# Language quarters between two mixes, both projections in one run, and a reordered launch

## The chip, the cores and the metric

The kernel runs on one core of a Trainium2 chip. The metric is the device time of one execution in microseconds; before the change the median of three runs is 516.37 us (514.84 to 516.96).

## The reference

128 graphs of 64 nodes with 512 features pass two layers, each added to its input and normalised by rows. The first mixes the nodes by the squared adjacency; the second is an attention whose weights come from a cosine similarity ("language") and a distance ("gravity").

```python
x = _layernorm(x + einsum('bnf,nm->bmf', x, adj * adj) + bias)
z_l = h @ W_lang.T; z_g = h @ W_grav.T; v = h @ W_V.T        # h is x of the line above
zn  = z_l / max(norm(z_l), EPS)
A_l = max(zn @ zn.T, 0) * not_eye
d2  = max(sq + sq.T - 2 * z_g @ z_g.T, 0)                    # sq: squared row norms of z_g
A_g = exp(-d2 / (2 * sigma**2)) * not_eye
K   = w_l * row_stochastic(A_l * adj) + (1 - w_l) * row_stochastic(A_g * adj)
out = layernorm(h + (K @ v) @ W_O.T)
```

## The kernel before

**Tiling.** The 128 graphs are cut into 16 groups of eight (512 rows of h, four pairs of two graphs). A 32-bit operand of a product is replaced by a high and a low 16-bit part, so most products come in threes (high by high, high by low, low by high). The gram of a weight (`W.T W`, 512 x 512) is symmetric, so of each only the lower triangle `l_lang`, `l_grav` is kept, with half of its diagonal: `p = l h` then gives `h.T p` as half of a sum that is made symmetric later. `M = W_V.T W_O.T` stands for both value weights.

**Units.** A projection has eight units: 0 to 3 are the four column blocks of language, 4 to 7 those of gravity. Unit c has the off-diagonal blocks below it, nine, six, three and no products of 128 x 128 x 512 (`project`, L492 to L528), and the 128 x 128 diagonal block, of which the lower triangle is done as three 64 x 64 quarters, the diagonal ones in part from both sides (`diagonal_blocks`, L530 to L559). Four quarters run at a time in the four corners of the array; to fill all corners, halves of h and l are also kept turned onto the other 64 partitions (`ht_turn`, `l_turn`), which SP copies by DMA.

**Order on TensorE (PE)**, per group g (`iteration`, L705 to L756), while the next group's front part is prepared: first half of the next group's mix (`mix`, four products at a time with 64 rows), language units 0, 1, 2, language quarters, second half of the mix, gravity units 4, 5, 6, two transposes of the attention of the group before (`kernel_t`), gravity quarters, attention of the group before, values 0, gram, values 1 to 3, spread. Order is that of the program; engines meet only at semaphores.

**Banks.** PSUM has eight banks: two `front` (mix, later attention), three `proj`, `ps_t`, `ps_v`, `ps_k`. Units 0, 1, 2, 3 use proj0, proj1, proj2, ps_t; units 4 to 7 use ps_k, proj0, proj1, proj2. A bank is written again when ScalarE has copied its high part (`p_high` L833, `u_high` for values) and VectorE (DVE) has subtracted it for the low part (`p_low` L1123, `u_low` L1113).

**DVE**, per group: `u_low` of the last value block; `add_bias` (L1071) twice, which empties the front banks of the first mix half into y; row statistics; the small chain of the attention of the group before (`gravities` L1173 to `row_factors` L1198); two `norm_rows`; `scale_rows`, `sum_sides` (this makes `ks_sb`, L1207); `p_low` 0, 1, 2; `add_bias`; `p_low` 3; `add_bias`; and so on with `kt_low`, gravity's four `p_low`, residuals, value blocks, similarities.

**SP** issues all DMAs in one order (L428 to L433): eight transposes of the next group's h (`transposes` L364), the copy of its rows into `h` (`keep_rows` L375, one DMA, which must land before y is written again), four turning copies (`turn` L390), the store of an older group, the load of a later x. GpSimd makes `h_lo` and `x_lo` and the powers.

**Launch** (from L770): gram of W_lang, first half of the first mix, transposes of W_O, second half, gram of W_grav, the four blocks of M, then the iterations. ScalarE copies the language gram out, DVE the gravity gram; ScalarE squares x for its norm and then sums the squares of the gravity gram.

Of the kernel before, what the change touches and what calls it, by code (L numbers as in the profile page):

```python
# [23 lines left out]
F16 = mybir.dt.float16  # L24
# [5 lines left out]
P = 128  # L30
# [28 lines left out]
def resnorm_graph_kernel(nc, x, adj, bias, w_lang, w_grav, w_v, w_o, gate, log_sigma, out):  # L59
# [20 lines left out]
    with ctx:  # L80
# [18 lines left out]
        ht_hi = [sb(f"ht_hi{i}", [P, DC, ROWS], F16) for i in range(2)]  # L99
        ht_lo = [sb(f"ht_lo{i}", [P, DC, ROWS], F16) for i in range(2)]  # L100
        ht_turn = sb("ht_turn", [P, 2, DC - 1, ROWS], F16)
# [51 lines left out]
        l_hi = {s: sb(f"l_{s}_hi", [P, NBLK, P], F16) for s in ("lang", "grav")}  # L153
        l_lo = {s: sb(f"l_{s}_lo", [P, NBLK, P], F16) for s in ("lang", "grav")}
        l_turn = sb("l_turn", [P, 2, 2, DC - 1, P], F16)
# [52 lines left out]
        last_ku_bank = [*front, ps_k, proj[0]]  # L208
        unit_bank = [*proj, ps_t, ps_k, *proj]
        value_bank = [ps_k, *proj]  # L210
        opening_value_bank = [ps_v, *proj]
        x_norm_start, x_norm_bank = ps_v[:, XN:XN + 1], front[0][:, 0:1]
        weight_bank = [*proj, ps_t]

# [13 lines left out]
        g_copied = sem("g_copied")  # L228
# [37 lines left out]
        h_kept = sem("h_kept")  # L266
# [5 lines left out]
        proj_done = sem("proj_done")  # L272
        phi_ready = sem("phi_ready")
# [72 lines left out]
        def _(sp):  # L346
# [17 lines left out]
            def transposes(g):  # L364

                for n, p in enumerate(MIXED):
                    if n == 2 and g is groups[1]:
                        keep_rows(g)
# [6 lines left out]
            def keep_rows(g):  # L375

                sp.wait_ge(h_ready, g.count(4, 4))
                if g is not groups[1]:
                    sp.wait_ge(sum_ready, g.prev().prev().count(4, 4))
                sp.dma_start(h[g.parity][:, :, :], y[:, :, :]).then_inc(h_kept, 16)  # L380

            def turn_weights():

                for side, s in enumerate(("lang", "grav")):
                    for part, (l, ready) in enumerate(((l_hi, wt_hi), (l_lo, wt_lo))):
                        sp.wait_ge(ready, 1 + side)
                        sp.dma_start(l_turn[L, side, part, 0:2, :], l[s][GR, 0:3:2, :]).then_inc(l_turned[side], 16)
                        sp.dma_start(l_turn[GR, side, part, :, :], l[s][L, 1:4, :]).then_inc(l_turned[side], 16)

            def turn(g):  # L390
# [3 lines left out]
                for part, (part_t, loaded) in enumerate(((ht_hi, ht_hi_loaded), (ht_lo, ht_lo_loaded))):  # L394
                    sp.wait_ge(loaded[g.parity], g.half * 64 + 64)
# [1303 lines left out]
```

## Time and profile before

| | before |
|---|---|
| median of three runs | 516.37 us |
| profiled execution, its own time | 517.51 us |
| its span | 515.7 us |
| PE busy | 502.5 us (97%), 5858 products |
| PE weight loads | 268.9 us (52%) |
| VectorE (DVE) busy | 425.8 us (83%) |
| ScalarE (ACT) busy | 408.2 us (79%) |
| GpSimd (POOL) busy | 256.5 us (50%) |
| chain that ended last | PE 84%, DMA 5%, DVE 4%, SP's queue 3%, ACT 2% |
| mean granted clock of PE | 0.996 |

The span is the profiled execution from its first to its last instruction; the execution's own time has 1.8 us around it. Products on PE are pipelined: one of 512 columns is shown 0.38 us long although the next starts earlier, so steps are read from start to start. On the other engines, too, an instruction's end can lie a little behind the start of the next.

### The profile page before, as it was taken

Reading aid. Unit: us, or ns where it says so; the run is one execution under the profiler, and the core shown is the slowest. Engines: PE = TensorE matmul, PEld = TensorE weight load, DVE = VectorE, ACT = ScalarE, POOL = GpSimd, SP = SyncE. Lnnn points to the kernel's source line nnn. Section 1 sums busy time; section 2 is a strip of 40 time slices with the busy share of each in tenths; the row PEclk is TensorE's granted clock in tenths of the full one; section 3 lists DMA queues with packets and bytes.
Section 4 is the critical chain, followed back from the end, with each engine's and each line's share of the span. In section 5 each row is a group of like instructions: output and inputs, shape, how many; then the busy total and the mean of one; then the engine's idle time right before and its main releaser. Section 6 shows DMA issues by size and latency. Waiting matters only on the chain.

```text
span 515.7 us, 15646 instructions
## 1 busy us (share of the span) xinstructions
PE 502.5 (97%) x5858; PEld 268.9 (52%) x5858; DVE 425.8 (83%) x1006; ACT 408.2 (79%) x844; POOL 256.5 (50%) x344
## 2 busy tenths in 40 slices
PE   9999899999999999999999999999999999999993
PEld 7544454645464544646464645546464645545461
DVE  1667879797898989798998989798988989797585
ACT  0668867878989898989889898889889886947536
POOL 1336365655474655555464655654564746435021
PEclk9999999999999999999999999999999999999998
DMA  8996275593766758574756658675757563646304
GB/s 221 307 155 152 65 176 99 154 196 79 244 117 205 145 168 203 167 189 129 204 105 215 136 174 188 173 193 143 200 106 222 117 202 78 168 124 140 117 3 163
DMA packets 99884, 81.77 MB, mean 159 GB/s; under 512 B 72976, under 2 KB 77328, under 8 KB 97936
## 3 DMA queue, kind: packets, MB, share of 16 engines
q1 hardware_dynamic: 99856, 81.39, 62.7%
q8 instruction: 18, 0.29, 0.2%
q14 instruction: 10, 0.08, 0.1%
HBM read 21.27 MB, written 16.78 MB: 74 GB/s over the span
## 4 chain that ended last, share of the span: by engine, by line
PE 84%; DMA 5%; DVE 4%; SPq 3%; ACT 2%; issue 1%; POOL 1%; POOLq 0%; ACTq 0%; DVEq 0%
PE proj L575 23%; PE proj L527 17%; PE ps_t L597 8%; PE ps_k L575 7%; PE proj L539 6%; PE ps_k L527 6%; DMA x_in<-in_x 5%; PE front L478 4%; PE ps_k L539 4%; PE ps_t L539 2%; PE ps_t L677 2%; PE front L677 2%; PE proj L798 1%; PE ps_v L641 1%; DVE p_lo L1125 1%
## 5 line engine op out<-in xcount | busy, mean ns | idle before, releaser
L1535 POOL TENSOR_TENSOR x_lo<-x_in,x_hi 128x512 f16<-128x512 f32 x60 | 71.1, 1188 | 51.5 <-DVE ks_sb L1209 38.2
L1540 POOL TENSOR_TENSOR h_lo<-y,h_hi 128x512 f16<-128x512 f32 x60 | 69.6, 1180 | 48.5 <-ACT h_hi L831 48.5
L575 PE MATMUL proj<-m_hi,ht_hi 128*64 128x512 f16 x384 | 73.9, 379 | 0.0
L575 PE MATMUL proj<-m_hi,ht_lo 128*64 128x512 f16 x384 | 73.8, 379 | 0.0
L575 PE MATMUL proj<-m_lo,ht_hi 128*64 128x512 f16 x384 | 73.8, 379 | 0.0
L539 PE MATMUL proj<-ht_turn,l_turn 64*64 64x512 f16 x432 | 68.1, 379 | 0.0
L837 ACT ACTIVATE p_hi<-proj 128x512 f16<-128x512 f32 x96 | 51.5, 594 | 18.1 <-PE proj L539 18.1
L1125 DVE TENSOR_TENSOR p_lo<-proj,p_hi 128x512 f16<-128x512 f32 x96 | 60.1, 681 | 4.0 <-ACT p_hi L837 3.7
L597 PE MATMUL ps_t<-p_hi,ht_hi 128*64 128x128 f16 x512 | 43.9, 219 | 3.0 <-DVE p_lo L1125 2.8
L890 ACT ACTIVATE o<-o,nmr,rstd 128x512 f32<-128x512 f32 x60 | 43.9, 803 | 2.4 <-POOL nmr L1561 1.7
L597 PE MATMUL ps_t<-p_lo,ht_hi 128*64 128x128 f16 x512 | 43.8, 219 | 0.0
L597 PE MATMUL ps_t<-p_hi,ht_lo 128*64 128x128 f16 x512 | 43.8, 219 | 0.0
L1078 DVE SCALAR_TENSOR_TENSOR y<-front,xinv,bias_b 128x512 f32<-128x512 f32 x60 | 43.2, 741 | 0.6 <-DMA h<-y 0.4
L885 ACT ACTIVATE o_square<-o,omean 128x512 bf16<-128x512 f32 x60 | 42.7, 717 | 0.4
L821 ACT ACTIVATE x_in<-x_in,xscale 128x512 f32<-128x512 f32 x60 | 42.8, 719 | 0.0
L816 ACT ACTIVATE x_square<-x_in 128x512 bf16<-128x512 f32 x60 | 37.3, 632 | 6.9 <-DMA x_in<-in_x 6.9
L1097 DVE BATCH_NORM_STATS2 stats<-y 128x6 f32<-128x512 f32 x64 | 42.1, 679 | 0.0
L831 ACT ACTIVATE h_hi<-y 128x512 f16<-128x512 f32 x60 | 36.1, 634 | 6.7 <-DVE y L1110 6.6
L827 ACT ACTIVATE x_hi<-x_in 128x512 f16<-128x512 f32 x60 | 37.6, 628 | 0.9
L527 PE MATMUL proj<-ht_hi,l_lang_hi 128*128 128x512 f16 x96 | 36.6, 381 | 0.0
L527 PE MATMUL proj<-ht_hi,l_lang_lo 128*128 128x512 f16 x96 | 36.4, 379 | 0.0
L527 PE MATMUL proj<-ht_lo,l_lang_hi 128*128 128x512 f16 x96 | 36.4, 379 | 0.0
(286 smaller groups left out, 1562.7 us busy)
## 6 DMA issues: line engine op xcount, KB each, us to landing
x_in<-in_x SPq DMA_DIRECT2D x32, 512.0 KB, 7.8
h<-y SPq DMA_DIRECT2D x15, 1024.0 KB, 5.1
out<-o SPq DMA_DIRECT2D x15, 1024.0 KB, 5.3
ht_turn<-ht_hi SPq DMA_DIRECT2D x16, 192.0 KB, 5.0
ht_turn<-ht_lo SPq DMA_DIRECT2D x16, 192.0 KB, 3.3
ht_turn<-ht_hi SPq DMA_DIRECT2D x16, 128.0 KB, 5.0
ht_turn<-ht_lo SPq DMA_DIRECT2D x16, 128.0 KB, 4.1
w_raw_lang<-in_L_gnn_W_lang SPq DMA_DIRECT2D x4, 256.0 KB, 3.5
```

Source lines behind the costliest of these rows:

```text
L527: pe.matmul(unit_bank[j][:, :], a[s][:, blk(k, c), :], b[g.parity][:, k, :], start=(n == 0), stop=False, skip_group_check=True)
L539: return pe.matmul(unit_bank[4 * side + c][cols, :], w, x, start=start, stop=True, skip_group_check=True)
L575: mm = pe.matmul(at[q * N:(q + 1) * N, :], a[g.parity][:, k, rows:rows + N], b[:, k, :], start=(n == 0), stop=(n == len(passes) - 1))
L597: mm = pe.matmul(ps_t[q * N:(q + 1) * N, p * P:(p + 1) * P], t[g.parity][:, c, b * N:(b + 1) * N], a[:, c, b, :, :].rearrange("p s n -> p ...
L821: act.activation(x_in[g.parity][:, p, :], x_in[g.parity][:, p, :], ACT.Copy, scale=xscale[g.parity][:, 0:1]).then_inc(xscaled_ready, 1)
L837: act.activation(p_hi[:, j % 4, :, j // 4, :], by_batch(unit_bank[j]), ACT.Copy).then_inc(phi_ready, 1)
L885: act.activation(o_square[:, p, :], o[:, p, :], ACT.Square, scale=D ** -0.5, bias=omean[:, p:p + 1], accum_out=ovar[:, p:p + 1]).then_inc( ...
L890: act.activation(o[:, p, :], o[:, p, :], ACT.Identity, scale=rstd2[:, p:p + 1], bias=nmr2[:, p:p + 1]).then_inc(out_ready, 1)
L1078: dve.scalar_tensor_tensor(out=y[:, MIXED[p], :], in0=front[p % 2][:, :], scalar=xinv[g.parity][:, 0:1], in1=bias_b[:, :], op0=ALU.mult, o ...
L1125: dve.tensor_tensor(p_lo[:, j % 4, :, j // 4, :], by_batch(unit_bank[j]), p_hi[:, j % 4, :, j // 4, :], ALU.subtract).then_inc(plo_ready, 1)
L1535: pool.tensor_tensor(x_lo[:, p, :], x_in[g.parity][:, p, :], x_hi[:, p, :], ALU.subtract).then_inc(xlo_ready, 1)
L1540: pool.tensor_tensor(h_lo[:, MIXED[n], :], rows[:, MIXED[n], :], h_hi[:, MIXED[n], :], ALU.subtract).then_inc(hlo_ready, 1)
```

## The change

In the iteration, PE does mix, language quarters, mix, units 0, 1, 2 of language and then units 6, 4, 5 of gravity; the gravity quarters stay behind the transposes. The quarters now open the language banks, in three rounds, of which the first needs no turned half; only one 64-row block of h and of l is turned, so two DMAs replace four. Units 4 to 7 use proj0, proj1, ps_k, proj2; value blocks use proj0, proj1, proj2, ps_k. DVE takes `u_low` of the last value block behind the two `add_bias`, and `p_low` 0 and the third `add_bias` ahead of `norm_rows`. SP turns before it keeps rows, and keeps them in two halves. ScalarE and GpSimd make the last quarter of x's high and low part earlier in the iteration; one square of x moves behind `p_high` 7. At the launch both mix halves follow each other into four banks, W_O's transposes come behind them in the order 2, 3, 0, 1, gravity's gram blocks 1 and 3 are copied by ScalarE, two of x's squares move to DVE, and x's norm comes one block of M later; in the opening iteration GpSimd's first `h_low` waits for `m_low`.

```diff
+        last_ku_bank = [*front, *proj[0:2]]
+        unit_bank = [*proj, ps_t, *proj[0:2], ps_k, proj[2]]
+        value_bank = [*proj, ps_k]
+        opening_value_bank = [ps_v, *proj[0:2], ps_k]
         x_norm_start, x_norm_bank = ps_v[:, XN:XN + 1], front[0][:, 0:1]
         weight_bank = [*proj, ps_t]
+        launch_front = [*front, ps_v, ps_k]
+        wo_bank = [*front, proj[2], ps_t]
+        WO_ORDER = (2, 3, 0, 1)
...
+            def keep_rows(g, half):
+
+                pairs = slice(half, PAIRS, 2)
+                sp.wait_ge(h_ready, g.count(4, 2 * half + 2))
+                if half == 0 and g is not groups[1]:
                     sp.wait_ge(sum_ready, g.prev().prev().count(4, 4))
-                sp.dma_start(h[g.parity][:, :, :], y[:, :, :]).then_inc(h_kept, 16)
+                sp.dma_start(h[g.parity][:, pairs, :], y[:, pairs, :]).then_inc(h_kept[half], 16)
...
+                sp.wait_ge(ht_hi_loaded[g.parity], g.half * 64 + 64)
+                sp.wait_ge(ht_lo_loaded[g.parity], g.half * 64 + 64)
+                sp.dma_start(ht_turn[L, :, :], ht[g.parity][GR, :, 1, :]).then_inc(ht_turned, 16)
+                sp.dma_start(ht_turn[GR, :, :], ht[g.parity][L, :, 0, :]).then_inc(ht_turned, 16)
...
                 transposes(groups[n + 1])
+                turn(groups[n + 1])
                 if n > 0:
-                    keep_rows(groups[n + 1])
-                turn(groups[n + 1])
+                    keep_rows(groups[n + 1], 0)
+                keep_rows(groups[n + 1], 1)
...
                         pe.wait_ge(wt_lo, 1 + j // 4)
                     if j < 3:
                         pe.wait_ge(m_copied, j + 1)
-                    if j == 4:
+                    if j == 6:
                         pe.wait_ge(norm_copied, 2)
-                elif j < 3:
-                    pe.wait_ge(ulo_ready, g.prev().count(4, j + 2))
-                if j > 4:
-                    pe.wait_ge(plo_ready, g.count(8, j - 4))
+                elif j == 6:
+                    pe.wait_ge(ulo_ready, g.prev().count(4, 4))
+                if j in (4, 5):
+                    pe.wait_ge(plo_ready, g.count(8, j - 3))
+                opens = first or j >= 4
                 passes = [(k, a, b) for k in range(c + 1, DC)
                           for a, b in ((l_hi, ht_hi), (l_hi, ht_lo), (l_lo, ht_hi))]
                 for n, (k, a, b) in enumerate(passes):
-                    if n == len(passes) - 1 and j == 2:
-                        pe.wait_ge(ht_turned, g.count(64, 64))
-                        if first:
-                            pe.wait_ge(l_turned[0], 64)
-                            pe.wait_ge(m_copied, DC)
-                        else:
-                            pe.wait_ge(t_ready, g.prev().count(1, 1))
...
                         if first:
-                            pe.wait_ge(l_turned[1], 64)
+                            pe.wait_ge(l_turned[1], 32)
                         if before:
                             pe.wait_ge(ks_ready, before.count(1, 1))
-                    pe.matmul(unit_bank[j][:, :], a[s][:, blk(k, c), :], b[g.parity][:, k, :],
-                              start=(n == 0), stop=False, skip_group_check=True)
-
...
+            def opening_waits(g):
+
+                pe.wait_ge(ht_hi_loaded[g.parity], g.half * 64 + 64)
+                pe.wait_ge(ht_lo_loaded[g.parity], g.half * 64 + 64)
+                pe.wait_ge(ulo_ready, g.prev().count(4, 3))
+                pe.wait_ge(t_ready, g.prev().count(1, 1))
+                pe.sem_inc(banks_clear, 1)
+
+            def diagonal_blocks(g, side, attended=None, nxt=None, opens=False):
...
+                    opening_waits(g)
                 for n, (w, x) in enumerate(products):
-                    quarter(0, L, L, w, x)
-                    quarter(1, GR, GR, w, x)
-                    quarter(1, GR, L, w, x, turned=0)
-                    quarter(0, L, GR, w, x, turned=0)
+                    quarter(2, L, L, w, x, start=(opens and n == 0))
+                    quarter(3, GR, GR, w, x, start=(n == 0))
+                    quarter(0, GR, L, w, x, start=(opens and n == 0))
+                    mm = quarter(1, L, GR, w, x, start=(opens and n == 0))
+                mm.then_inc(quarters_done, 1)
+                if opens:
+                    pe.wait_ge(ht_turned, g.count(32, 32))
+                    pe.sem_inc(turned_clear, 1)
                 for n, (w, x) in enumerate(products):
-                    quarter(0, L, L, w, x, turned=0)
-                    quarter(3, GR, GR, w, x, start=(n == 0))
-                    quarter(1, GR, L, w, x)
-                    mm = quarter(2, L, GR, w, x, turned=1)
-                mm.then_inc(proj_done, 2)
+                    quarter(1, L, L, w, x, start=(opens and n == 0))
+                    quarter(0, GR, GR, w, x, start=(opens and n == 0))
+                    quarter(0, GR, L, w, x, turned=True)
+                    mm = quarter(1, L, GR, w, x, turned=True)
+                if not opens:
+                    mm.then_inc(proj_done, 2)
+                pe.wait_ge(quarters_done, g.count(2, side + 1))
+                pe.sem_inc(quarters_clear, 1)
                 for n, (w, x) in enumerate(products):
                     if attended and n == len(products) - 1:
                         attend_waits(g, attended, nxt)
                     quarter(3, L, L, w, x, start=(n == 0))
-                    quarter(3, GR, GR, w, x, turned=2)
-                    quarter(2, GR, L, w, x, turned=1)
-                    mm = quarter(2, L, GR, w, x)
-                mm.then_inc(proj_done, 2)
+                    quarter(2, GR, GR, w, x, start=(opens and n == 0))
+                    quarter(2, GR, L, w, x)
+                    mm = quarter(3, L, GR, w, x)
+                if not opens:
+                    mm.then_inc(proj_done, 2)
 
...
                     mix(nxt, 0)
+                if not first:
+                    diagonal_blocks(g, 0, opens=True)
+                    if has_next:
+                        mix_waits(nxt, 1)
+                        pe.sem_inc(mix_clear, 1)
+                        mix(nxt, 1)
                 project(g, 0, first)
                 if first:
...
                     pe.matmul(ps_k[:, 2:2 + DC], ones[:, :], ssq[:, 2:2 + DC], start=True, stop=True).then_inc(norm_done, 1)
                 project(g, 1, first)
                 project(g, 2, first, mixed=nxt)
-                diagonal_blocks(g, 0)
                 if first:
+                    diagonal_blocks(g, 0)
                     pe.wait_ge(xsum_ready, 2)
                     pe.wait_ge(xbase_ready, 1)
                     x_norm(split, x_norm_start)
-                if has_next:
                     mix(nxt, 1)
+                project(g, 6, first)
                 project(g, 4, first)
-                project(g, 5, first)
-                project(g, 6, first, before=before)
+                project(g, 5, first, before=before)
                 if has_prev:
                     kernel_t(before)
                 diagonal_blocks(g, 1, before, nxt)
...
                 kt_high(before)
                 if has_split:
                     x_high(split, 2)
-                p_high(g, 4, False)
-                if has_square:
-                    x_squares(third, 0)
-                p_high(g, 5, False)
-                p_high(g, 6, False)
-                p_high(g, 7, False)
+                for j in range(4, 8):
+                    p_high(g, j, False)
...
                 if has_next:
                     if has_square:
+                        x_squares(third, 0)
                         x_squares(third, 1)
                         x_squares(third, 2)
                         x_squares(third, 3)
@@ -986,6 +1019,8 @@
                     if has_split:
                         x_scaled(split, 3)
                     h_high(nxt, 3)
+                    if has_split:
+                        x_high(split, 3)
...
+            pe.wait_ge(factors_ready, 1)
+            mix(Group(0, 0), 1, first=True, banks=launch_front[2:])
 
             pe.wait_ge(o_moved, 16)
...
-                x_squares(Group(0, 1), p, first=True)
-            act.wait_ge(g_copied, DC)
+            for k in (1, 3):
+                act.wait_ge(gw_done, DC + k + 1)
+                act.activation(l_f32["grav"][:, blk(k, 0) * P:(blk(k, 0) + k) * P], weight_bank[k][:, 0:k * P], ACT.Copy)
+                for q in range(2):
+                    factor = half_of[:, 2 * (k // 2) + q:2 * (k // 2) + q + 1]
+                    copy = act.activation(l_f32["grav"][:, blk(k, k) * P + q * N:blk(k, k) * P + (q + 1) * N],
...
+                                          weight_bank[k][:, k * P + q * N:k * P + (q + 1) * N], ACT.Copy, scale=factor)
+                copy.then_inc(g_copied[k], 1)
+            for k in range(DC):
+                act.wait_ge(g_copied[k], 1)
             act.activation(square[1][:, 0:NBLK * P], l_f32["grav"][:, :], ACT.Square,
                            accum_out=ssq[:, 1:2]).then_inc(sq_summed, 1)
+            for p in range(2):
+                x_squares(Group(0, 1), p, first=True)
             for s_n, s in enumerate(("lang", "grav")):
...
                 if has_next:
                     add_bias(nxt, 0)
                     add_bias(nxt, 1)
+                    u_low(before, 3)
                     row_stats(nxt, 0)
                     row_stats(nxt, 1)
                     row_moments(nxt, 0)
+                else:
+                    u_low(before, 3)
                 gravities(before)
                 row_sums(before)
                 scaled_sums(before)
@@ -1358,15 +1404,15 @@
                 inverse_sums(before)
                 row_factors(before)
                 if has_next:
+                    add_bias(nxt, 2)
+                p_low(g, 0)
+                if has_next:
                     norm_rows(nxt, 0)
                     norm_rows(nxt, 1)
                 scale_rows(before)
                 sum_sides(before)
-                p_low(g, 0)
                 p_low(g, 1)
                 p_low(g, 2)
-                if has_next:
-                    add_bias(nxt, 2)
                 p_low(g, 3)
                 if has_next:
...
+            dve.wait_ge(x_loaded[1], 32)
+            for p in range(2, PAIRS):
+                dve.scalar_tensor_tensor(out=x_square[:, p, :], in0=x_in[1][:, p, :], scalar=1.0, in1=x_in[1][:, p, :],
+                                         op0=ALU.mult, op1=ALU.mult, accum_out=xssq[:, p:p + 1]).then_inc(xssq_ready, 1)
...
+                pool.wait_ge(wt_lo, 2 + DC)
...
                     x_scale(third)
                     x_back(third)
-                ln2(before)
                 if has_split:
                     x_low(split, 3)
+                ln2(before)
```

## Rows read from the trace of the kernel before

**Rows 1.** The view by stretches: length, busy time (instructions) by engine, clock, DMA share, GB/s.
```profile
core 0: us, PE busy (x) PEld busy (x) DVE busy (x) ACT busy (x) POOL busy (x), PEclk, DMA share, GB/s
...
sum 114.79, PE 114.79 PEld 60.76 DVE 101.81 ACT 100.53 POOL 64.18; mean PE 28.70 PEld 15.19 DVE 25.45 ACT 25.13 POOL 16.05
...
218.23:228.05 9.82, 9.82 (x82) 4.37 (x81) 9.51 (x23) 8.86 (x15) 4.09 (x7) 1.00 0.66 193
```

**Rows 2.** PE's waits, whole span: who waited for whom, total, times, longest.
```profile
PE ps_t L597 <- DVE p_lo L1125: 2.8, 2, 1.8
...
PE ps_k L804 <- ACT p_lo L1047: 0.8, 1, 0.8
```

**Rows 3.** PE in order of time: start, length, line, product (start to start counts).
```profile
218.03 0.38 PE L478 MATMUL front<-x_lo,wmix_hi 64*64 64x512 f16 x2
218.34 0.39 PE L527 MATMUL proj<-ht_hi,l_lang_hi 128*128 128x512 f16 x1
218.57 0.38 PE L527 MATMUL proj<-ht_lo,l_lang_hi 128*128 128x512 f16 x1
...
222.03 0.38 PE L527 MATMUL proj<-ht_hi,l_lang_lo 128*128 128x512 f16 x1
222.33 0.40 PE L539 MATMUL proj<-ht_hi,l_lang_hi 64*64 64x512 f16 x2
...
224.73 0.39 PE L478 MATMUL front<-x_lo,wmix_hi 64*64 64x512 f16 x4
225.05 0.39 PE L527 MATMUL ps_k<-ht_hi,l_grav_hi 128*128 128x512 f16 x1
...
228.95 0.38 PE L648 MATMUL ps_v<-ident,ks_sb 128*128 128x128 f32 x2
```

**Rows 4.** DVE in order of time in the same iteration.
```profile
218.23 0.68 DVE L1115 TENSOR_TENSOR uv<-proj,uv 128x512 f16<-128x512 f32 x1
218.83 1.40 DVE L1078 SCALAR_TENSOR_TENSOR y<-front,xinv,bias_b 128x512 f32<-128x512 f32 x2
...
225.25 0.42 DVE L1209 TENSOR_TENSOR ks_sb<-c_sb 128x256 f32<-128x256 f32 x1
225.60 1.88 DVE L1125 TENSOR_TENSOR p_lo<-proj,p_hi 128x512 f16<-128x512 f32 x3
227.39 0.74 DVE L1078 SCALAR_TENSOR_TENSOR y<-front,xinv,bias_b 128x512 f32<-128x512 f32 x1
228.05 0.68 DVE L1125 TENSOR_TENSOR p_lo<-ps_t,p_hi 128x512 f16<-128x512 f32 x1
```

**Rows 5.** ScalarE in the same iteration: the copies of the first two units.
```profile
223.88 1.08 ACT L837 ACTIVATE p_hi<-proj 128x512 f16<-128x512 f32 x2 [0.83 <-PE proj L539]
```

**Rows 6.** Order of time at the launch: PE to DVE, and DVE to PE.
```profile
43.68 0.39 PE L478 MATMUL front<-x_lo,wmix_hi 64*64 64x512 f16 x4
...
44.21 1.41 DVE L1078 SCALAR_TENSOR_TENSOR y<-front,xinv,bias_b 128x512 f32<-128x512 f32 x2 [0.20 <-PE front L478]
...
59.74 1.85 DVE L1125 TENSOR_TENSOR p_lo<-proj,p_hi 128x512 f16<-128x512 f32 x3
...
61.74 0.25 PE L597 MATMUL ps_t<-p_hi,ht_hi 128*64 128x128 f16 x2 [1.83 <-DVE p_lo L1125]
```

**Rows 7.** SP in order of time; then DMA issues (median us to landing) and turns' landing.
```profile
240.23 1.27 SPq L372 DMA_TRANSPOSE ht_lo<-h_lo  x1
...
242.24 0.63 SPq L396 DMA_DIRECT2D ht_turn<-ht_hi  x1
...
h<-y SPq DMA_DIRECT2D x15, 1024.0 KB, 5.1
...
ht_lo<-h_lo SPq DMA_TRANSPOSE x64, 2.5
...
DMA to landing us min/median/max: 2.4/4.2/5.3
```

**Rows 8.** ScalarE and DVE in order of time in the third iteration.
```profile
117.06 0.63 ACT L816 ACTIVATE x_square<-x_in 128x512 bf16<-128x512 f32 x1 [1.59 <-DMA x_in<-in_x]
...
118.30 1.89 DVE L1125 TENSOR_TENSOR p_lo<-proj,p_hi 128x512 f16<-128x512 f32 x3 [1.37 <-ACT p_hi L837]
```

## Prediction before the result was known

> **What bounds the kernel now.** I first read the busy time of four steady iterations [rows 1]: in 114.8 us TensorE (PE) has no gap at all, VectorE (DVE) is busy for 25.45 of every 28.70 us, ScalarE for 25.13 and GpSimd for 16.05. The period of the loop is thus the length of PE's instruction list, and DVE is the engine that has least room beside it, 3.3 us. The list of PE's waits comes next: beside the first and last microseconds of the program only 2.8 us before the gram's first product and 0.8 us at the launch stand out [rows 2]. Third, PE in order of time around the edges between its tile shapes [rows 3], where full busy time still hides something. Last, DVE and ScalarE in order of time in the same iteration [rows 4, 5], because their copies out of PSUM set when a bank may be written again. Everything below counts in the iteration whose mix ends at 218.03.
>
> **The moved quarters: what PE saves.** Products of one shape follow each other at 0.216 us (from 218.57 to 222.03 in 16 steps [rows 3]). From the 64-row mix to the 128-row projection the steps are 0.31 and 0.23 (218.03, 218.34, 218.57), so one change of shape costs 0.11 us; 222.03 to 222.33 and 224.73 to 225.05 show the same step the other way and again. Before, the iteration goes mix, projection, quarters and mix, projection, transposes, quarters; after, both mixes and the language quarters lie together and both projections follow in one run. The numbers of products are unchanged: 36 quarters a side, four at a time, so nine steps, and 18 products for each projection. Two changes of shape go, 0.22 us an iteration, in 15 iterations 3.3 us. Below this, nothing is gained if another wait swallows it.
>
> The Trainium skill, "TensorEngine Tiling (Array Packing)", Key Properties, says that a change of tiling mode, not merely of tile, drains TensorE. The trace agrees, with the 0.11 us above; by that rule alone the loop would give the 3.3 us. The same page, PSUM Bottleneck, says that tiling speeds up TensorE but not the copying out of PSUM, which may then bound. That rule speaks against this change, and by it the next paragraph's wait decides.
>
> **What DVE must now do before PE's 31st product.** The gravity units use the banks proj0 and proj1 again, now for the units with nine and six products (calls 4 and 5). Call 5 waits for the second `p_low`, the copy that empties proj1. When would PE be there? The language quarters (nine steps) and the second mix (three) end with a start at 218.03 + 12 x 0.216 = 220.62; then 220.93 and 221.16 by the two steps above; 18 products of language and 3 + 9 of gravity come first, so call 5 begins at 221.16 + 29 x 0.216 = 227.42.
>
> And DVE? It begins the new order with `add_bias`, which waits for the mix. The same pair at the launch starts 0.53 us after the start of the mix's last products (43.68 to 44.21 [rows 6]), so here at 218.56; before, `u_low` filled that gap from 218.23 [rows 4]. From `u_low` at 218.23 to the first `p_low` at 225.60 lie 7.37 us of work. All of it still comes before the second `p_low`, only `u_low` two places later. Added ahead of it are the third `add_bias` (227.39 to 228.05: 0.66) and the first `p_low` (0.60: three take 1.88, of which the last has 0.68). The second `p_low` so starts at 218.56 + 7.37 + 0.66 + 0.60 = 227.19 and ends 0.68 later [rows 4], at 227.87. From the end of such a `p_low` to PE's waiting product it takes 0.15 us (59.74 + 1.85 = 61.59 to 61.74 [rows 6]): 228.02. PE is 0.60 us late.
>
> ScalarE is not the cause: its two copies began at 223.88 [rows 5], after both units were complete; now the first unit is complete at about 222.7 and the second at 224.0, so both copies are there by 225.1. The first `p_low` ends at 225.27, and call 4, due at 221.16 + 20 x 0.216 = 225.48, sees it at 225.42: no wait, but a margin of 0.06.
>
> After call 5's six products (1.30 us) come the transposes, which started at 228.95 [rows 3]: now at 229.32, 0.37 later. Behind that point the list and its shapes are as before. What stands behind the waiting product is all of PE's iteration, and everybody waits for it; the 0.22 us saved are inside the 0.60. So each of the 14 iterations with a next group costs **+0.37 us, in all +5.2 us**. Bounds: if DVE's order ran without a late copy, -0.22; if each of my four joints (0.53, 0.66, 0.60, 0.15) is 0.1 too short, +0.77. I take +0.37, since every joint has its own row. The last iteration has no mix and no `add_bias`: -0.2.
>
> **Other waits that the change makes.** The second mix needs the front banks empty 1.94 us after the first: the two `add_bias` take 1.40 [rows 4], so end at 219.96, and with 0.15 PE could go at 220.11, before its turn at 220.19. Nothing, with 0.08 to spare; a delay there goes into the same 0.60, for DVE's chain starts at the mix whatever PE does. The turned halves are needed 0.86 us after the mix: the last transpose is issued at 240.23 and lands 2.5 us later [rows 7], the two turns take 0.63 to issue each, and the second, issued at 243.36, lands between 2.4 and 5.3 after it: 245.8 to 248.7. The next iteration wants it at 218.03 + 29.07 + 0.86 = 247.96. I take the low end, since only two small copies are under way; the top end would fit into the 0.60. On SP the row copies now stand behind the turns. The first half is issued at 243.99 and lands 2.4 to 5.1 us later (a small turn, the whole copy [rows 7]): 246.4 to 249.1; the next `add_bias` wants it at 218.56 + 29.07 = 247.63. Half the bytes, in the middle (3.7), come within 0.1 us of it. I cost it at nothing, with a top end of 1.5 us an iteration. The split wait, the `x_high` and `x_low` that move forward and `ln2` behind `x_low` lie on ScalarE and GpSimd, with 3.6 and 12.6 us free in a period [rows 1]: nothing.
>
> **Launch and the early iterations.** PE waits 0.8 us for ScalarE's sum of squares, behind four squares of x and DVE's gravity copies [rows 2]. With the copies on two engines and the squares of x behind the sum, this goes; but x's own norm now waits for two squares on DVE. I take -0.5 (between -0.8 and +0.5). In the opening PE's longest wait, 1.8 us, ends with DVE's `p_low`; GpSimd now holds back its `h_low` there, which can only shorten or shift it: -0.3 (0 to -1.8). The other 1.0 us of the 2.8 [rows 2] comes when ScalarE stands 1.59 us on x's transfer ahead of `p_high` 5 and DVE 1.37 us behind it [rows 8]; that square moves behind the four copies: -1.0.
>
> **Sum.** 5.2 - 0.2 - 0.5 - 0.3 - 1.0 = +3.2 us. Set against the profiled execution itself, 517.51 us (span 515.7) would become 520.7, and from the median of 516.37, which is 1.1 below it, 519.6.
>
> **Rivals.** (1) *DVE keeps pace*: the second `p_low` is done by 227.3 and PE meets no new wait. For it: PE has no steady wait today, and DVE is 3.3 us a period idle. Against it: that idle time lies elsewhere; of the 9.82 us from 218.23 to 228.05 DVE is busy 9.51 [rows 1], the rest being the gaps inside its chain. Then 15 x -0.22 - 1.8 = -5.1: **511.3 us, faster**. (2) *The copy of the rows comes late*: first half behind the turns, `add_bias`, second mix and DVE's whole chain behind it. It decides from a landing over 3.65 us. For it: the whole copy takes 5.1; against it: half the bytes. At a landing of 4.4 it is 0.7 us x 14 = +9.8 on top: **529 us**. (3) *Partial*: DVE is late by 0.2 to 0.3 only, which the two saved changes of shape pay for; then -1.8 to -0.5 remain: **515 us, no change**.
>
> **How the numbers follow.** Forecast 0.50 (own range 517.5 to 521.5), DVE keeps pace 0.28, late rows 0.12, partial 0.10. Less than 0.5%, 2.6 us, can't be told from no change here. Faster: 0.28 and a third of the partial cases, 0.32. Same: the rest of the partial ones and the quarter of the forecast's cases below 518.95, 0.20. Slower: 0.48. The range 511 to 523 leaves out most of the late rows and the best of the first rival.
>
> **What would show it.** In the profile after, PE should stand about 0.6 us once an iteration before a projection product into proj1, released by DVE's `p_low`; the period should be 29.07; the steps into and out of the quarters between the mixes should be 0.216. A period of 28.48 without that wait proves the first rival; a wait before the second mix, with DVE's `add_bias` idle on h<-y, the second. The 0.8 us at the launch and the 1.59 us of ScalarE should be gone. I am wrong if DVE's second `p_low` starts before 226.7 in this iteration's time.

## The result and the profile after

The changed kernel takes 527.28 us (526.65 to 528.31), the kernel before 516.37: a ratio of 1.020, with a 95% interval of 1.016 to 1.0244. The prediction said 519.6, with a range up to 523. The sign was right and the size was not. The profiled execution has a span of 524.8 us, 9.1 more than before; the medians are 10.9 apart. What follows is worked out from the two profiled executions.

The page of the changed kernel, busy time by engine and the chain that ended last:

```profile
PE 504.4 (96%) x5858; PEld 273.3 (52%) x5858; DVE 437.2 (83%) x1005; ACT 409.5 (78%) x846; POOL 258.0 (49%) x344
...
PE 52%; DVE 25%; issue 7%; DMA 7%; ACT 4%; SPq 2%; POOL 2%; DVEq 1%; POOLq 0%; ACTq 0%
```

PE has the same 5858 products. What changed hands is the chain: PE's share falls from 84% to 52%, VectorE's rises from 4% to 25%, and 7% is "issue", time in which an engine waits for nothing that the profile shows.

Waits of the changed kernel (who for whom: total, times, longest):

```profile
PE proj L533 <- DVE p_lo L1167: 6.8, 13, 1.3
PE front L487 <- DVE y L1120: 1.7, 2, 1.2
...
DVE y L1120 <- DMA h<-y: 4.7, 8, 1.8
```

The first line is the forecast wait, the one missing from [rows 2]. The other two are the row copy, which the prediction put at nothing. PE in order of time in one iteration (beside [rows 3]):

```profile
221.05 0.38 PE L487 MATMUL front<-x_lo,wmix_hi 64*64 64x512 f16 x2
...
223.61 0.41 PE L487 MATMUL front<-x_lo,wmix_hi 64*64 64x512 f16 x4
223.96 4.06 PE L533 MATMUL proj<-ht,l_lang_f 128*128 128x512 f16 x18
227.85 0.81 PE L533 MATMUL ps_k<-ht,l_grav_f 128*128 128x512 f16 x3
228.58 2.12 PE L533 MATMUL proj<-ht,l_grav_f 128*128 128x512 f16 x9
231.15 1.47 PE L533 MATMUL proj<-ht,l_grav_f 128*128 128x512 f16 x6 [0.46 <-DVE p_lo L1167]
232.46 0.38 PE L674 MATMUL ps_v<-ident,ks_sb 128*128 128x128 f32 x2
```

From the 9 products of unit 4 to the 6 of unit 5 it is 2.57 us instead of 9 x 0.216 = 1.94: PE is 0.63 late. The 0.46 in brackets is smaller because the end of a product is shown behind the start of the next. Unit 4 is late too, by 0.08: from the 3 products of unit 6 (`ps_k`) to its 9 it is 0.73 instead of 3 x 0.216 = 0.65, and the first `p_low` ends 0.06 before it. VectorE in the same iteration (beside [rows 4]):

```profile
220.97 0.40 DVE L1212 SCALAR_TENSOR_TENSOR a_sb<-s_sb,ps_v 128x256 f32<-128x256 f32 x1
221.59 1.41 DVE L1120 SCALAR_TENSOR_TENSOR y<-front,xinv,bias_b 128x512 f32<-128x512 f32 x2 [0.22 <-DMA h<-y]
...
226.91 0.17 DVE L1243 TENSOR_TENSOR cfac<-dinv,rk 128x8 f32<-128x8 f32 x1
227.18 0.75 DVE L1120 SCALAR_TENSOR_TENSOR y<-front,xinv,bias_b 128x512 f32<-128x512 f32 x1
227.84 0.68 DVE L1167 TENSOR_TENSOR p_lo<-proj,p_hi 128x512 f16<-128x512 f32 x1
...
230.41 1.28 DVE L1167 TENSOR_TENSOR p_lo<-proj,p_hi 128x512 f16<-128x512 f32 x2
```

The best measure of one iteration is the time from the mix's last products to `kernel_t`, since it is the same work in every version: 228.95 - 218.03 = 10.92 before, forecast 11.29, here 232.46 - 221.05 = 11.41. But every second steady iteration takes 11.70, and its period from spread to spread is 29.47 and not 29.2. Three periods are longer still: the second 30.79, the third 30.02, the fourteenth 30.18, against 29.07 forecast for all.

So the theory to test was: (A) VectorE's chain to the second `p_low` holds PE, as forecast; (B) something adds 0.2 in every second period; (C) the row copy is late where the transposes are late; (D) symmetric_sums, 0.69 us before, now takes 1.61 in 12 of 15 iterations, because GpSimd's `x_low` of pair 3 has moved beside it. Rivals: that VectorE as a whole has become too slow, that the copy holds every iteration, that D is the main cost.

### The profile page after: what moved, and what is told of

The parts are those of the page before. It is cut to its first block, busy times and chain, and to the rows that moved or that the text cites. A ratio compares the mean times of both kernels' runs of the same rounds, so it can differ in the third digit from the quotient of the medians.

```text
span 524.8 us, 15734 instructions
## 1 busy us (share of the span) xinstructions
PE 504.4 (96%) x5858; PEld 273.3 (52%) x5858; DVE 437.2 (83%) x1005; ACT 409.5 (78%) x846; POOL 258.0 (49%) x344
## 4 chain that ended last, share of the span: by engine, by line
PE 52%; DVE 25%; issue 7%; DMA 7%; ACT 4%; SPq 2%; POOL 2%; DVEq 1%; POOLq 0%; ACTq 0%
PE proj L601 18%; PE ps_t L623 7%; PE proj L533 7%; DMA h<-y 5%; PE proj L555 5%; DVE p_lo L1167 4%; DVE stats L1139 3%; DVE y L1152 2%; PE ps_k L555 2%; DVE uv L1157 2%; PE proj L796 2%; PE ps_t L703 2%; DVE deg L1225 2%; PE front L703 2%; PE ps_k L601 2%
## 5 line engine op out<-in xcount | busy, mean ns | idle before, releaser
L601 PE MATMUL proj<-m_hi,ht 128*64 128x512 f16 x752 | 118.4, 380 | 0.0
L601 PE MATMUL proj<-m_lo,ht 128*64 128x512 f16 x376 | 72.2, 379 | 0.0
L533 PE MATMUL proj<-ht,l_lang_f 128*128 128x512 f16 x288 | 65.1, 380 | 0.0
L601 PEld LDWEIGHTS proj<-m_hi,ht 128*64 128x64 f16 x752 | 43.1, 110 | 40.8 <-issue 6.1
L533 PE MATMUL proj<-ht,l_grav_f 128*128 128x512 f16 x240 | 57.0, 380 | 6.9 <-DVE p_lo L1167 6.8
L623 PEld LDWEIGHTS ps_t<-p_hi,ht 128*64 128x64 f16 x1024 | 43.4, 110 | 5.3 <-issue 3.0
L623 PE MATMUL ps_t<-p_hi,ht 128*64 128x128 f16 x1024 | 44.7, 219 | 1.3 <-DVE p_lo L1167 1.1
L533 PEld LDWEIGHTS proj<-ht,l_lang_f 128*128 128x128 f16 x288 | 26.9, 98 | 36.6 <-issue 6.6
L623 PE MATMUL ps_t<-p_lo,ht 128*64 128x128 f16 x512 | 43.8, 219 | 0.0
L601 PE MATMUL ps_k<-m_hi,ht 128*64 128x512 f16 x256 | 41.2, 380 | 0.0
```

Of the source, the lines that this page charges most:

```text
L533: mm = pe.matmul(unit_bank[j][:, :], a[s][:, blk(k, c), :], b[g.parity][:, k, :], start=(opens and n == 0), stop=not opens, skip_group_che ...
L601: mm = pe.matmul(at[q * N:(q + 1) * N, :], a[g.parity][:, k, rows:rows + N], b[:, k, :], start=(n == 0), stop=(n == len(passes) - 1))
L623: mm = pe.matmul(ps_t[q * N:(q + 1) * N, p * P:(p + 1) * P], t[g.parity][:, c, b * N:(b + 1) * N], a[:, c, b, :, :].rearrange("p s n -> p ...
```

## Experiments

Each is the changed kernel with the edit shown. Ratios are to executions of the kernel before made beside each, with medians of 516.7 to 517.3 us; the interval behind a ratio is at 95%.

**1. The third `add_bias` back behind the third `p_low`.**

```diff
-                if has_next:
-                    add_bias(nxt, 2)
                 p_low(g, 0)
...
                 p_low(g, 2)
+                if has_next:
+                    add_bias(nxt, 2)
                 p_low(g, 3)
```

> The changed kernel with one edit: VectorE does the third add_bias behind the third p_low again, as the kernel before does, and not ahead of the first. Theory (VectorE's chain from the first add_bias to the second p_low is too long): the third add_bias with the gap ahead of it is 0.66 + 0.34 = 1.0 us of that chain, PE's wait of 0.46 us before unit 5 goes whole, the steady periods fall from 29.2 and 29.47 to about 28.75 and 29.0, and the time from 527.3 to about 520.8 (519.5 to 522). Rival (the copy of the rows, or GpSimd beside VectorE, holds the loop): the wait of 0.46 goes from unit 5 to another place, before the second mix or the turned quarters, and the time stays above 525.

Measured: 518.11 us, ratio to the kernel before 1.002 (1.0006 to 1.0034), 9 us better; span 516.1. Most steady periods are 28.5 to 28.6 and 28.7, 0.7 less each. The same rows of PE and VectorE:

```profile
196.13 3.40 PE L533 MATMUL proj<-ht,l_grav_f 128*128 128x512 f16 x15
199.36 0.38 PE L674 MATMUL ps_v<-ident,ks_sb 128*128 128x128 f32 x2
...
194.58 0.17 DVE L1243 TENSOR_TENSOR cfac<-dinv,rk 128x8 f32<-128x8 f32 x1
194.68 0.69 DVE L1167 TENSOR_TENSOR p_lo<-proj,p_hi 128x512 f16<-128x512 f32 x1
```

The fifteen products of units 4 and 5 now run through in 3.23 us, and mix to `kernel_t` is 10.69, or 10.87 in every second iteration. (A) holds, and it alone is most of the loss. The gain is above the expected 6.5 because the steady periods fell by 0.7 and not by the 0.46 in brackets (PE was 0.63 late at unit 5 and 0.08 at unit 4), because the fourteenth fell from 30.18 to 28.72 (experiment 2 says why), and because the launch of this execution was 1.1 shorter (experiment 7). Against this stands the thirteenth period, 30.63 instead of 29.10: the first half of the row copy took 5.2 us to land there.

**2. GpSimd beside VectorE.** `x_low` of pair 3 waits for symmetric_sums:

```diff
                 if has_split:
+                    pool.wait_ge(s_ready, g.count(1, 1))
                     x_low(split, 3)
```

> The changed kernel with one edit: GpSimd's x_low of pair 3 waits for VectorE's symmetric_sums, so that the two no longer run side by side. Both theories: symmetric_sums falls from 1.61 back to 0.69 us. Theory (the slowing is off the path, since similarities waits for PE's spread anyway and add_bias for the mix): similarities start 0.06 us earlier, 0 to -0.06 us an iteration, time 526.5 to 527.3, the same. Rival (GpSimd beside VectorE is what the forecast missed): at least the missing 0.25 us an iteration comes back, 12 x 0.25 = 3 us, time 524 or less.

The line of symmetric_sums before, after, and here (count: least, median and most ns):

```profile
L1152 DVE TENSOR_TENSOR s_sb<-s_sb,t_sb x15: 691/691/693, 71.7 to 474.0; 128x512 f32<-128x512 f32 x15
```
```profile
L1194 DVE TENSOR_TENSOR s_sb<-s_sb,t_sb x15: 691/1607/1618, 70.7 to 483.4; 128x512 f32<-128x512 f32 x15
```
```profile
L1194 DVE TENSOR_TENSOR s_sb<-s_sb,t_sb x15: 691/693/693, 71.1 to 485.9; 128x512 f32<-128x512 f32 x15
```

The slowing is real and is GpSimd's: it goes with the overlap. The time stays at 528.4 (ratio 1.0201, 1.0173 to 1.0229): the 0.9 us is off the path, since similarities waits for PE's spread whether symmetric_sums is short or long. The rival falls. In one place the same slowing does hit the path, the fourteenth iteration of the changed kernel, where `sum_sides` falls beside GpSimd's two `h_low` and PE waits 1.3 us behind it:

```profile
464.69 1.26 DVE L1251 TENSOR_TENSOR ks_sb<-c_sb 128x256 f32<-128x256 f32 x1
...
464.35 2.62 POOL L1591 TENSOR_TENSOR h_lo<-y,h_hi 128x512 f16<-128x512 f32 x2 [3.40 <-ACT h_hi L867]
```

`sum_sides` takes 0.42 elsewhere ([rows 4]), and in experiment 1, where it comes ahead of `h_low`, here too. Both slowed instructions read two operands from SBUF. The Trainium skill, "SBUF — State Buffer", Who interferes with whom, says that such a VectorE instruction contends with a GpSimd instruction that reads SBUF, and that the later one blocks. The runs agree, with 0.69 to 1.61 and 0.42 to 1.26: GpSimd was first both times (`x_low` at 218.67, symmetric_sums at 218.78; `h_low` 0.34 ahead of `sum_sides` in the rows above); `u_low` and `p_low`, which read one operand from PSUM, kept their 0.68.

**3. The loop's edge.** One pass of VectorE's hardware loop is two iterations, so the jump from its end to its start, its edge, comes in every second one. Here the order of instructions is the same, and the loop is cut behind the two `add_bias`:

```diff
                     similarities(g)
+                    if has_split:
+                        add_bias(split, 0)
+                        add_bias(split, 1)
...
                 if has_next:
-                    add_bias(nxt, 0)
-                    add_bias(nxt, 1)
                     u_low(before, 3)
```

> The changed kernel with the same instructions in the same order, but VectorE's hardware loop is cut at another place: behind the two add_bias, and not ahead of them (the first iteration's and the last one's stand outside the loop accordingly). Theory (every second period is 29.47 and not 29.2 because VectorE's jump to the loop's start now stands between similarities and add_bias, where nothing covers it: add_bias starts 1.66 us after the spread in these and 1.45 in the others): all steady periods become about 29.2, add_bias 1.45 in all, 6 x -0.22 = -1.3 us, time 526.0. Rival (the alternation comes from the two buffers of the rows and of the transposed rows, so from DMA): the periods still alternate, 527.3.

```profile
191.06 0.40 DVE L1212 SCALAR_TENSOR_TENSOR a_sb<-s_sb,ps_v 128x256 f32<-128x256 f32 x1
191.57 1.41 DVE L1120 SCALAR_TENSOR_TENSOR y<-front,xinv,bias_b 128x512 f32<-128x512 f32 x2
...
196.89 0.17 DVE L1243 TENSOR_TENSOR cfac<-dinv,rk 128x8 f32<-128x8 f32 x1
197.34 0.75 DVE L1120 SCALAR_TENSOR_TENSOR y<-front,xinv,bias_b 128x512 f32<-128x512 f32 x1 [0.29 <-issue]
```

The alternation is gone: the steady periods are all 29.2 to 29.3, and `add_bias` starts 1.35 after the spread in the iterations that had 1.66. The periods fell by 0.19 only, since a part of the cost moved: in these iterations the third `add_bias` now starts 0.45 after `cfac`, the last instruction of the small chain; in the changed kernel it is 0.34 there, and 0.27 in the iterations without the edge. The time is 527.34 (ratio 1.0200), no change that the times can tell: I had counted six such periods, there are four, 4 x 0.19 = 0.8 us. So the cause of the alternation is shown by the trace; its worth in time is seen only in experiments 5 and 7. Before the change, the loop ended with the 0.68 us `u_low`, which hid the edge.

**4. The copy ahead of the turns.**

```diff
+                if n > 0:
+                    keep_rows(groups[n + 1], 0)
                 turn(groups[n + 1])
-                if n > 0:
-                    keep_rows(groups[n + 1], 0)
```

> The changed kernel with one edit: SyncE issues the first half of the row copy ahead of the two turns, and not behind them. Theory (the copy is late in the second, third and fourteenth iteration only, add_bias 1.6, 0.75 and 0.2 us behind its place): these three periods fall from 30.79, 30.02 and 30.18 to about 29.3, 29.3 and 30.0, the others keep 29.2 and 29.47; -2.4 us, time 524.9. Rival (the late copy sets add_bias in every iteration, as its idle time ahead of add_bias, put down to the copy 8 times, says): add_bias starts 0.2 us earlier everywhere and 12 x 0.2 comes on top, time 522 or less. The turned halves then come 0.64 us later, which has 1.4 us to spare.

Measured: 523.35 us (1.0116, 1.0093 to 1.0138), 3.9 better, more than expected. The second and third period fall to 29.48 and 29.50. The second iteration's `add_bias`, after and here:

```profile
103.64 1.41 DVE L1120 SCALAR_TENSOR_TENSOR y<-front,xinv,bias_b 128x512 f32<-128x512 f32 x2 [1.81 <-DMA h<-y]
```
```profile
101.44 1.41 DVE L1120 SCALAR_TENSOR_TENSOR y<-front,xinv,bias_b 128x512 f32<-128x512 f32 x2
```

The steady periods of 29.2 became 29.08, so the copy held `add_bias` by 0.1 us there as well: neither theory had it whole. The turns are issued no later: they wait for the last transpose to land (2.5 us [rows 7]), and SP stood idle in this time with the ready copy behind it. But in the second iteration, with the copy under way, the second turn lands 4.2 us after its issue (4.1 in experiment 5) and not 3.3, and PE waits for it. PE's waits for turned halves, after and here:

```profile
PE proj L555 <- DMA ht_turn<-ht: 0.4, 1, 0.4
```
```profile
PE proj L555 <- DMA ht_turn<-ht: 1.3, 2, 0.8
```

This is why the second period falls to 29.48 and not to 29.08; the third keeps the loop's edge.

**5. All three cures.** Edits 1, 3 and 4 together:

> The three edits of e1, e3 and e4 together: the third add_bias behind the third p_low, VectorE's loop cut behind the two add_bias, the first half of the row copy ahead of the turns. Theory (the three terms add up, and what is left is the saving on PE, two changes of tile shape): every steady period 28.70 - 0.22 = 28.48 us; from the 516.1 us of span with the third add_bias moved alone, 1.7 + 0.7 + 2.0 us of late copies, 6 x 0.2 of the loop's edge and 5 x 0.1 of the copy in the other iterations go: span about 510, time about 512 (511 to 513.5), faster than the kernel before by 0.8%. Rival (a further wait stands close behind, in the turned halves or at the second mix): steady periods stay at 28.6 or more, time 514 to 517.

Measured: **512.81 us**, ratio 0.9921 (0.9892 to 0.9951), faster than the kernel before. Its chain, by engine:

```profile
PE 85%; DVE 6%; DMA 2%; ACT 2%; POOL 2%; issue 1%; SPq 1%; POOLq 0%; DVEq 0%; ACTq 0%
```

Two of PE's waits, the first of them in the opening iteration:

```profile
PE ps_t L623 <- DVE p_lo L1167: 1.1, 1, 1.1
...
PE proj L555 <- DMA ht_turn<-ht: 1.0, 2, 0.6
```

Four steady iterations by the view of stretches (columns as in [rows 1]), and then one iteration of PE in order of time:

```profile
186.38:300.25 113.87, 113.87 (x1427) 63.43 (x1425) 104.67 (x237) 100.92 (x209) 64.73 (x84) 1.00 0.62 157
```
```profile
215.76 0.38 PE L487 MATMUL front<-x_lo,wmix_hi 64*64 64x512 f16 x2
...
226.45 0.38 PE L674 MATMUL ps_v<-ident,ks_sb 128*128 128x128 f32 x2
```

In the steady loop PE has no gap again. The four periods take 113.87 against 114.79 in [rows 1]: 28.47 each against 28.70, and mix to `kernel_t` is 10.69 against 10.92. That is the saving of 0.22 that the change was worth on PE. The rival, a further wait close behind, falls for the steady loop. It holds for the first two periods, 29.07 and 29.29, where PE waits 1.0 us in all for the turned halves, in the second mostly as a price of edit 4.

**6. Which term is which.** Three runs take the set apart. The second `p_low` right behind the first, the third `add_bias` left where the change put it:

> The changed kernel with one edit: the second p_low right behind the first, ahead of the two norm_rows, scale_rows and sum_sides; the third add_bias stays where the change put it. Theory (PE waits for the place of the second p_low in VectorE's order and for nothing else): p_low of unit 1 starts about 1.9 us earlier, PE's wait ahead of unit 5 goes, and the last product of unit 5, which waits for the third p_low and for sum_sides, is not late by more than 0.1: -0.4 x 13 = -5.2 us, time 522. Rival (VectorE as a whole is too slow for the period, not one place in its order): the wait comes back at the last product of unit 5 or at the next copies, time 525 or more.

521.0 us (1.0082, 1.005 to 1.0114), steady periods 28.71 to 28.77 and 28.98. PE's wait of 6.8 us in 13 iterations becomes

```profile
PE proj L533 <- DVE p_lo L1167: 0.8, 1, 0.8
```

so PE waited for one place in VectorE's order. The 0.25 that is left above the 28.47 of experiment 5 stands at unit 4 (0.09 late) and at the last product of unit 5 (0.15), still behind the third `add_bias`. VectorE as a whole is not too slow; experiment 5 runs with 104.67 us of VectorE in 113.87.

Edits 1 and 4 without the loop's edge:

> The edits of e1 and e4 without that of e3: third add_bias behind the third p_low, first half of the copy ahead of the turns, VectorE's loop cut where it was. Theory (the loop's edge costs 0.2 us in six iterations once nothing else covers it): periods alternate between 28.45 and 28.7, time 1.2 us above e5_three, about 513.3. Rival (the edge is covered by something else): same as e5_three.

514.21 us, ratio 0.9951 (0.9931 to 0.9972), 1.4 above experiment 5; periods alternate between 28.46 and 28.71. The intervals of the two times overlap, but the periods show it: the edge is worth 0.25 each time once nothing covers it.

Edits 1, 2, 3 and 4:

> The edits of e5_three and that of e2 (x_low of pair 3 waits for symmetric_sums). Theory (GpSimd slows VectorE's symmetric_sums by 0.9 us, but off the path): the same time as e5_three within 0.5 us, though VectorE is busy for 11 us less. Rival (in the faster loop the slowing is on the path): faster than e5_three by 1 us or more.

513.71 us, ratio 0.9936 (0.9913 to 0.9959): not faster than experiment 5, though VectorE is busy for 424.1 us and not 433.2. The rival falls again. Periods of 28.50 and 28.57 instead of 28.47 hint that the later `x_low` costs a little; the intervals overlap.

**7. Two single terms.** In front of the third `add_bias`, only the wait for the mix is left; the other four stand ahead of `gravities`:

> The changed kernel with one edit: of the third add_bias's five semaphore waits, the four on the copied rows, their halves and the scale of x are put ahead of gravities, 2 us earlier in VectorE's order, where they are long fulfilled; only the wait for the mix is left in front of the instruction. Theory (the add_bias starts 0.34 us after cfac because the waits stand in a row behind a short instruction, with nothing running that covers them): the gap falls to 0.1 to 0.2 us, the second p_low comes 0.15 to 0.25 us earlier, and so does PE: 14 x -0.2 = -2.8 us, time 524.5. Rival (the gap is the chain from cfac or the start-up of this instruction): the gap stays at 0.34 and the time at 527.3.

```profile
195.17 0.24 DVE L1150 BATCH_NORM_AGGREGATE mv<-stats 128x2 f32<-128x6 f32 x2
195.44 0.43 DVE L1222 SCALAR_TENSOR_TENSOR a_sb<-e_sb,mask 128x256 f32<-128x256 f32 x1
...
197.33 0.17 DVE L1247 TENSOR_TENSOR cfac<-dinv,rk 128x8 f32<-128x8 f32 x1
197.44 0.75 DVE L1124 SCALAR_TENSOR_TENSOR y<-front,xinv,bias_b 128x512 f32<-128x512 f32 x1
```

From `cfac` to `add_bias` it is now 0.11 in every iteration of the loop instead of 0.26 to 0.34, so the waits were the gap. But `gravities`, also behind short instructions, starts 0.27 after `mv` and not 0.15 as in the changed kernel, so the periods fall by 0.1 only (29.08, 29.38) and the time, 526.59 (1.0189, 1.0165 to 1.0212), can't tell it. The mechanism is shown, my gain was too large. The size of the gap is not the waits' alone: the same five take 0.20 in the two iterations outside the loop, and 0.45 in experiment 3 behind the loop's edge. What the loop adds to them stays open.

The kernel before, once more:

> The kernel before, profiled once more, to see how much the launch differs from one execution to the next: the first spread stood at 72.34 us before and at 71.40 in the changed kernel, which the prediction took as a gain of 0.8. Theory (a gain of the launch): 72 to 72.7 again, and steady periods of 28.70. Rival (noise of the loads at the start): 71.5 or less.

```profile
70.91 0.43 PE L641 MATMUL ps_v<-r_sb,w_spread 64*64 64x256 f32 x2
...
133.31 1.41 DVE L1078 SCALAR_TENSOR_TENSOR y<-front,xinv,bias_b 128x512 f32<-128x512 f32 x2 [1.93 <-DMA h<-y]
```

517.47 us, steady periods 28.70, but its first spread is at 70.91, not at 72.34. In the versions with the changed launch it lies between 70.30 and 72.58. The 0.8 us at the launch, which the change was to remove [rows 2], is missing from this second profile of the kernel before, too. So a gain or a loss of the launch can't be read from single traces, and what the launch part is worth stays open. The second row shows that the row copy can be late in the kernel before, too, in single iterations.

## Why the prediction missed, point by point

- **The saving on PE: right.** Two changes of shape, 0.22 us an iteration; experiment 5 measures 0.23.
- **The second `p_low` as the new bound: right.** The wait stands where it was forecast, PE 0.63 late at unit 5 against 0.60 forecast, and experiments 1 and 6 remove it. The Trainium skill, "TensorEngine Tiling (Array Packing)", PSUM Bottleneck, says that tiling speeds up TensorE and not the copying out of PSUM, which may then bound. A copy out of PSUM did bound here, with the 0.63, but by its place in VectorE's order: experiment 5 makes the same copies, and PE has no gap.
- **The sum of VectorE's joints: mis-sized.** "Every joint has its own row" was the argument for no margin. The third `add_bias` follows a 0.17 us instruction with five waits in front and starts 0.26 to 0.34 after it, where I had let it follow at once, as `norm_rows` did in the kernel before (0.08): this joint had no row. And I took the 0.53 from mix to `add_bias` from the launch, outside the loop; in every second iteration the loop's edge makes it 0.76, since `u_low` no longer covers it, and without edge and late copy it is 0.44. The 0.15 from `p_low` to PE is 0.06. In iterations without edge and late copy these errors cancel: 29.08 in experiment 4, 29.07 forecast, which is luck. Mix to `kernel_t` took 11.41 and 11.70, not 11.29; the eleven steady periods measured lie above the 29.07, four by 0.4 (the edge) and seven by 0.03 to 0.21 (0.8 of it the row copy), 2.6 us in all.
- **The row copy, "I cost it at nothing": the step that failed.** In the steady loop I had 3.65 us of room for the landing of the first half. It landed after 3.1 to 3.2, but the room was smaller: in the iteration shown it was issued at 218.37 and wanted 1.35 after the spread (experiment 4), at 221.49, so 3.1. The copy held `add_bias` by 0.1 to 0.2 in every second steady iteration, 0.8 us in all. And I worked it out for a steady iteration alone. In the second and third (by the periods; the second is the one that [rows 8] call the third) the transposes come later, the turns wait for them, and the copy behind the turns starts later by as much: 1.72 and 0.95 above the forecast period, 2.7 us together (this holds the 1.0 us that I had expected back there: ScalarE's wait for x went, and the copy took its place). Experiment 4 takes 1.8 of the 2.7 back and leaves the late turned halves and the loop's edge. In single iterations the landing reaches 5.2 (the thirteenth of experiment 1). The second rival, priced at 529 with a chance of 0.12, was right in kind: experiment 4 gives back 3.9 us. That its price lies near the measured time is luck: it had the copy 0.7 late in all 14 iterations.
- **"ScalarE and GpSimd have free time: nothing": right for the sum in the steady loop, wrong as a reason.** A GpSimd instruction that moves into its own free time can still lengthen VectorE's beside it: 0.92 us in each of 12 iterations off the path, and 0.84 of the 1.1 above the forecast in the fourteenth period, where one such instruction is on it.
- **Launch and opening, -0.8: open.** The first spread came 0.9 earlier, but executions of one kernel differ by 1.4 there, more than the term. The last iteration (-0.3 against -0.2) was right.

These are 2.6 + 2.7 + 1.1 = 6.4 us above fourteen periods of 29.07. The launch and the last iteration each came 0.1 lower than forecast, and the forecast's own sum of periods is 0.2 above fourteen times 29.07; so 6.0, which with rounding is the 9.1 measured against 3.2. Set beside the periods of experiment 4, the 6.4 are 2.8 of the row copy, 2.0 of the loop's edge (five periods by 0.4), 0.8 of `sum_sides`, 0.4 of late turned halves in the second period and 0.3 of small rest.

## What to carry to other kernels

When work is pulled together on the bounding engine, list what the engine that empties its banks must do between two fixed marks, and count the semaphore waits and the loop's edge into it: the instruction that used to hide them may be the one that moved. Work the transfers out for the first iterations as well as for a steady one, and ask of every queue what stands ready behind an instruction that waits. A change that loses may need only its order mended: here one line of VectorE's order, one of SP's and the place of a loop's edge turned 2% slower into 0.8% faster.

## What was not expected of the hardware

- Five semaphore waits ahead of an instruction held it for 0.15 to 0.23 us behind one of 0.17 us in the loop (0.26 to 0.34 from start to start, 0.11 with one wait), and for nothing that shows behind one of 0.68 us.
- The edge of a hardware loop delayed VectorE by 0.31 us where it stood between two short stretches (`add_bias` 0.82 after the start of `similarities`' last instruction, 0.51 without the edge, both in experiment 4); the period grew by 0.25 in experiment 7 and 0.4 in experiment 4. Behind the 0.68 us `u_low` of the kernel before it cost nothing that shows.
- A copy of half the rows, 512 KB, landed after 3.2 us in the median of experiment 5, and after up to 5.9 in single iterations of experiment 1; the whole, 1024 KB, took 5.1 in the median ([rows 7]).
